# Transposing the normalised rows by DMA in place of TensorE, in a fused attention and FFN layer on eight cores

## What was changed

Each tile of y is transposed by one DMA of SyncE's queue, straight from its bf16 buffer to AT. TensorE's transposes and ScalarE's copies go. ScalarE casts tiles 0 to 3 in a row, then scales and casts tiles 4 to 7 in turn, all ahead of the first gate exponential; from tile 2 on each cast waits for the DMA that reads its buffer's previous tile. The loads of the FFN weights are cut into 16 pieces of 512 columns each.

```diff
 def tensor(t):
-        def y_transpose(tt, part, use):
...
-            for k in range(8):
-                ins = t.transpose(p(psT, k * 128, [1, 128]),
-                                  b(YB[tt % 2] + (part * 8 + k) * 128, [1, 128]),
-                                  b(IDB, [1, 128]))
-            ins.then_inc(s_yt, 1)
...
-                idx += 1
-                if 3 <= idx < 11:
-                    y_transpose((idx - 3) // 2, (idx - 3) % 2, idx - 3)
...
 def router(tt):
-            need((s_ye, 2 * tt + 2))
+            need((d_yt[tt], 16))
...
 def ffn(tt, oc, c0=0, w=512):
-            need((d_wt[oc], 16))
-            need((s_ye, 2 * tt + 2))
+            need((d_wt[oc], 256))
+            need((d_yt[tt], 16))
...
             ffn_low(tt, oc, ffn(tt, oc))
-            if idx < 7:
-                y_transpose(4 + (idx + 1) // 2, (idx + 1) % 2, 9 + idx)
...
 def scalar(s):
         def y_cast(tt):
             s.wait_ge(s_n1, N1_NO[tt])
             if tt >= 2:
-                s.wait_ge(s_yt, 2 * tt - 2)
+                s.wait_ge(d_yt[tt - 2], 16)
             s.activation(b(YB[tt % 2], [1, DM]), f(R1[tt], [1, DM]), ACT.Copy).then_inc(s_yb, 1)
-
-        def y_unload(tt, part):
-            s.wait_ge(s_yt, 2 * tt + part + 1)
-            s.activation(b(AT + part * 8192 + tt * 128, [1024, 8], [1, 128]),
-                         p(psT, 0, [128, 8], [1, 128]), ACT.Copy).then_inc(s_ye, 1)
...
+        for tt in range(4):
+            y_cast(tt)
+        for tt in range(4, 8):
+            scales(tt, tt + 1)
+            y_cast(tt)
...
 def gpsimd(g):
+        def load_wt(oc):
+            for q in range(16):
+                load(WT[oc] + 512 * q, wt_in, oc * 128, NI * 512, 512 * q, 512, d_wt[oc])
...
-            load(WT[oc + 1], wt_in, (oc + 1) * 128, NI * 512, 0, 8192, d_wt[oc + 1])
+            load_wt(oc + 1)
...
 def sync(y):
+        for tt in range(8):
+            y.wait_ge(s_yb, tt + 1)
+            y.dma_start_transpose(out=b(AT + tt * 128, [1024, 16], [1, 128]),
+                                  in_=b(YB[tt % 2], [1, DM])).then_inc(d_yt[tt], 16)
         for tt in range(7):
             y.wait_ge(s_n2v, tt + 1)
```

More of the change, by code:

```diff
@@ L213, in build_program @@
     d_r = [sem(f"d_r{t}") for t in range(8)]
+    d_yt = [sem(f"d_yt{t}") for t in range(8)]
     d_out = sem("d_out")
     s_proj, s_sc, s_tr, s_pv = sem("s_proj"), sem("s_sc"), sem("s_tr"), sem("s_pv")
-    s_wo, s_yt, s_rt, s_xt, s_ffn = (sem("s_wo"), sem("s_yt"), sem("s_rt"), sem("s_xt"),
-                                     sem("s_ffn"))
+    s_wo, s_rt, s_xt, s_ffn = sem("s_wo"), sem("s_rt"), sem("s_xt"), sem("s_ffn")
     s_par, s_flag, s_bm, s_rec, s_norm = (sem("s_par"), sem("s_flag"), sem("s_bm"),
@@ L230, in build_program @@
                                       sem("s_yb"))
-    s_ye, s_gex, s_se, s_n2s = sem("s_ye"), sem("s_gex"), sem("s_se"), sem("s_n2s")
+    s_gex, s_se, s_n2s = sem("s_gex"), sem("s_se"), sem("s_n2s")
     s_fill = sem("s_fill")
@@ L506, in tensor @@
             spare.append(k)
-        def y_transpose(tt, part, use):
[L509 to L513, removed]
-            for k in range(8):
-                ins = t.transpose(p(psT, k * 128, [1, 128]),
-                                  b(YB[tt % 2] + (part * 8 + k) * 128, [1, 128]),
-                                  b(IDB, [1, 128]))
-            ins.then_inc(s_yt, 1)
-        idx = 0
         for oc in range(4):
@@ L540, in router, with low_transpose @@
             spare.append(k)
-        def low_transpose(tt, before):
+        def low_transpose(tt):
             need((s_scx, tt + 1))
-            need(before)
+            need((s_se, tt) if tt else (s_at, 32))
             t.transpose(p(psT, 0, [1, 128]), b(SCX[tt % 4], [1, 128]),
@@ L568, in tensor @@
         on = [ffn(0, 0), ffn(1, 0)]
-        low_transpose(0, (s_ye, 8))
+        low_transpose(0)
         on.append(ffn(2, 0))
-        low_transpose(1, (s_se, 1))
+        low_transpose(1)
         on.append(ffn(3, 0))
         ffn_low(0, 0, on[0])
-        low_transpose(2, (s_se, 2))
+        low_transpose(2)
         on.append(ffn(0, 1))
         ffn_low(1, 0, on[1])
-        low_transpose(3, (s_se, 3))
+        low_transpose(3)
         on.append(ffn(1, 1))
@@ L580, in tensor @@
             ffn_low(*x, k)
-        need((s_se, 4))
-        y_transpose(4, 0, 8)
         rest = [(tt, oc) for oc in range(1, 4) for tt in range(4)][2:]
@@ L590, in tensor @@
             if idx >= 8:
-                low_transpose(idx - 4, (s_ye, 16) if idx == 8 else (s_se, idx - 4))
+                low_transpose(idx - 4)
         for oc in range(2):
             k = ffn(4, oc)
-            low_transpose(6 + oc, (s_se, 6 + oc))
+            low_transpose(6 + oc)
             ffn_low(4, oc, k)
@@ L1020, in scalar @@
             low_unload(tt)
-        y_unload(4, 0)
         rest = [(tt, oc) for oc in range(1, 4) for tt in range(4)][2:]
@@ L1025, in scalar @@
                 norm2(tt)
[L1026 to L1029, removed]
             if idx in (1, 3, 5, 7):
@@ L1131, in gpsimd @@
         g.wait_ge(s_at, 32)
-        load(WT[0], wt_in, 0, NI * 512, 0, 8192, d_wt[0])
+        load_wt(0)
         load(ART, ar_in, 0, NI * 136, 0, NI * 136, d_ar)
```

## The program it belongs to

```python
x = _layernorm(x + sliding_window_attention(x))   # 32 heads of 64, window 512, difference-of-Gaussians bias, sinks; @ Wo
# FFN: a dense layer plus the two best of eight low-rank experts
base = jnp.einsum('btd,od->bto', x, weight)                 # 2048 x 2048
logits = jnp.einsum('btd,ed->bte', x, router_w)             # 8 experts
topk_vals, topk_idx = jax.lax.top_k(softmax(logits), 2)     # normalised to w_dense
Ax = jnp.einsum('nd,erd->ner', x_flat, lora_A)              # rank 16
expert_out = jnp.einsum('ner,ne,eor->no', Ax, w_dense, lora_B) * SCALING
x = _layernorm(x + base + expert_out)
```

## The kernel as it stood

| | before |
|---|---|
| median of 3 runs | 894.43 us (893.16 to 895.51) |
| profiled execution | 894.23 us, span 892.5 us |
| TensorE busy | 823.8 us, 92% of the span |
| VectorE, ScalarE, GpSimd busy | 491.5, 451.3, 122.7 us |
| chain that ended last | TensorE 78%, DMA 8%, issue 5%, VectorE 4%, ScalarE 3% |

### One profiled run, no edit

One profiled execution on the slowest core, in us unless ns is written; L12 is line 12 of the kernel. 1 busy time (PEld: TensorE's weight loads), 2 busy tenths in 40 slices (PEclk: granted clock), 3 DMA queues, 4 the chain that ended last, 5 costly groups with the idle time before them and its releaser, 6 DMA issues.

```text
span 892.5 us, 17684 instructions; the slowest of 8 cores (887.3 to 892.5 us)
## 1 busy us (share of the span) xinstructions
PE 823.8 (92%) x5637; PEld 462.9 (52%) x5637; DVE 491.5 (55%) x1276; ACT 451.3 (51%) x993; POOL 122.7 (14%) x233
## 2 busy tenths in 40 slices
PE   3599999999999999999999999994699999998996
PEld 1354565565665665656556546552344455454443
DVE  2026656665666666566665656663365436556443
ACT  2145676776767767677767666662310432143101
POOL 7001301301301201211121050030000000000000
PEclk9889999999999999999999999998699999999998
DMA  9999879979789799599599699369419575002312
GB/s 124 161 172 141 111 111 129 102 135 144 88 148 125 82 153 116 90 151 133 91 156 121 93 160 165 84 123 206 79 46 206 121 149 95 1 1 115 122 48 95
DMA packets 150858, 104.74 MB, mean 117 GB/s; under 512 B 115024, under 2 KB 138576, under 8 KB 149232
## 3 DMA queue, kind: packets, MB, share of 16 engines
q0 software_dynamic: 32544, 53.52, 40.4%
q1 hardware_dynamic: 118224, 50.08, 32.2%
HBM read 117.53 MB, written 8.49 MB: 141 GB/s over the span
## 4 chain that ended last, share of the span: by engine, by line
PE 78%; DMA 8%; issue 5%; DVE 4%; ACT 3%; POOL 1%; DVEq 0%; SPq 0%; ACTq 0%; POOLq 0%
PE psS L345 11%; PE psS L554 9%; PE psS L373 9%; PE psP L373 8%; PE psS L399 8%; PE psP L358 7%; PE psP L345 5%; PE psS L436 5%; PE psT L466 4%; DMA sb<-xt 4%; DMA sb<-sb 4%; PE psT L452 3%; PE psS L358 3%; ACT sb L915 2%; PE psP L399 2%
## 5 line engine op out<-in xcount | busy, mean ns | idle before, releaser
L665 DVE CUSTOM_DVE_ANT_0 sb<-psS,sb 128x640 f32<-128x640 f32 x256 | 217.8, 883 | 182.5 <-PE psS L436 150.5
L915 ACT ACTIVATE sb<-sb 128x641 bf16<-128x641 f32 x256 | 211.5, 828 | 126.1 <-DVE sb L665 122.8
L345 PE MATMUL psS<-sb 128*128 128x512 bf16 x496 | 119.1, 383 | 1.5 <-DMA sb<-wk 1.0
L554 PE MATMUL psS<-sb 128*128 128x512 bf16 (+1 forms) x448 | 99.5, 375 | 0.0
L677 DVE TENSOR_SCALAR sb<-sb 128x640 bf16<-128x640 bf16 x256 | 88.7, 389 | 14.1 <-DVE sb L674 0.5
L399 PE MATMUL psS<-sb 128*128 128x512 bf16 x386 | 87.2, 379 | 0.1
L373 PE MATMUL psP<-sb 128*128 128x256 bf16 x736 | 86.6, 273 | 0.1
L373 PE MATMUL psS<-sb 128*128 128x256 bf16 x736 | 85.4, 273 | 0.6 <-DVE sb L665 0.4
L358 PE MATMUL psP<-sb 128*128 128x512 bf16 x368 | 83.8, 380 | 0.0
L345 PE MATMUL psP<-sb 128*128 128x512 bf16 x272 | 66.7, 386 | 15.1 <-DMA sb<-xt 15.1
L881 ACT ACTIVATE sb<-sb 128x512 f32<-128x512 f32 (+2 forms) x192 | 76.1, 469 | 7.9 <-DMA sb<-gscr 7.9
(11 more groups left out here) (114 smaller groups left out, 815.0 us busy)
## 6 DMA issues: line engine op xcount, KB each, us to landing
sb<-gscr SPq DMA_DIRECT2D x32, 320.0 KB, 11.5
sb<-wt POOLq DMA_DIRECT2D x4, 2048.0 KB, 15.3
sb<-wv POOLq DMA_DIRECT2D x56, 128.0 KB, 7.7
sb<-wk POOLq DMA_DIRECT2D x56, 128.0 KB, 10.4
sb<-wq POOLq DMA_DIRECT2D x56, 128.0 KB, 9.9
y<-sb SPq DMA_DIRECT2D x14, 512.0 KB, 3.3
sb<-xt POOLq DMA_DIRECT2D x12, 512.0 KB, 39.9
sb<-wo POOLq DMA_DIRECT2D x12, 512.0 KB, 25.5
```

The source lines that it names most:

```text
L345: ins = t.matmul(bank(k, [1, 512]), b(WK[a % 2] + i * 128, [1, 128]), b(XT[c] + i * 512, [1, 512]), start=(i == 0), stop=(i == NI - 1))
L554: t.matmul(bank(k, [1, w]), b(AT + i * 1024 + tt * 128, [1, 128]), b(WT[oc] + i * 512 + c0, [1, w]), start=(i == 0), stop=False)
L665: v.tensor_tensor_reduce(out=f(SX[hh], [1, 640]), in0=p(psS[hh], T1 if c % 2 else T0, [1, 640]), in1=f(table, [1, 640]), scale=1.0, scalar ...
L915: s.activation(b(pslot(u, hh), [1, 641]), f(SX[hh], [1, 641]), ACT.Exp, bias=f(st + 4 * hh + 2, [1, 1]), scale=-1.0, accum_out=f(st + 8 + ...
```

## A guess before measuring

The prediction took TensorE to bound the touched stages: -7.2 us of transposes + 4 us of gate delay = -3.2 us, perhaps another microsecond from waits that close up; 890.5 us, range 885 to 901.

## Timing with the edit

The kernel needs nearly the same time, 0.31% more.

| | before | after |
|---|---|---|
| median of 13 runs each | 893.91 us (893.16 to 895.51) | 896.74 us (894.88 to 898.78) |
| ratio, 95% interval | | 1.0031 (1.0023 to 1.0040) |
| profiled execution, span | 894.23, 892.5 us | 896.31, 894.8 us |
| TensorE busy | 823.8 us | 811.6 us |

The kernel became slower by 2.8 us, although TensorE had less to do. Its busy time fell by 12 us in this trace, but 79 of the 5,509 matmul records of the kernel after are missing there; in the trace of the first experiment, where none is missing, TensorE is busy for 816.8 us, 7.0 us less than before.

The account below looks back on a forecast made before the run.

Parts of the forecast that it names:

- TensorE is relieved of 16 x 0.45 = 7.2 us of transposes, all on its path: Projection and FFN on TensorE: 16 groups of eight transposes go, 7.2 us saved, half in each stage.
- The casts of tiles 6 and 7 hold up the gates: ScalarE: with two buffers these casts wait for the transposes of tiles 4 and 5, ahead of the gate exponentials; 4 us.
- With 8 us a transpose, tile 4 lands near 751: DMA transposes of tiles 4 and 5: landing near 751 and 756, so the gate exponential comes some 4 us late.
- Which wait binds: ScalarE ahead of the gates: cast of tile 7 waits for tile 5's transpose and ends near 758; exponential 4 us late.
- near 756: DMA transpose of tile 5: its forecast landing time, at 8 us a transpose.
- Scaling the 640-column transpose by its width: DMA transpose of 2048 columns: scaled by 3.2, 3.9 us to issue; landing 5 to 8 us quiet, 13 beside weight loads.
- The strongest case against the forecast: Tiles 4 and 5 beside the last weight load: 13 us each in turn, exponential 14 us after 757.1, near 901 us.
- The weight pieces arrive long before their use: FFN weight loads cut into pieces: claimed to land well before they are needed; no time was added for them.

Follow-up runs that it names:

- the first experiment: The changed kernel with the casts of tiles 6 and 7 moved behind the gate exponentials and small low-rank copies; ratio 0.9921 to the kernel before.

## Afterwards

### Why the prediction was wrong

The main cause: the cast of tile 6, which stands on ScalarE ahead of the last norm1 scale and the gate exponentials, waits 9.7 us for the DMA transpose of tile 4, and that transpose takes 14.3 us because the last FFN weight load shares the DMA with it. TensorE then stands idle for 7.2 us at a place where it had not waited. With the casts of tiles 6 and 7 moved behind the gates, and nothing else, the ratio to the kernel before went from 1.0031 to 0.9921, though the transpose still took 13.8 us. With only the weight load held back the transpose landed in 4.3 us, and the ratio was 0.9941.

The small transposes named here are those of the low-rank factors, one per tile; TensorE does them between FFN groups, and they wait for the gates. The delay of the gates is read from the start of the router to the second small transpose: 15.57 us before, 24.93 us after.

- **TensorE is relieved of 16 x 0.45 = 7.2 us of transposes, all on its path: right.** The projection of tiles 4 to 7, from its first group to the router, went from 750.39 - 691.56 = 58.83 us to 745.97 - 690.72 = 55.25 us, the 3.6 us that eight groups of 0.45 us make. In the FFN the stretch behind the second small transpose became 2.6 us shorter, of the other 3.6; a slower clock, below, took 1.5 us back (the second small transpose of tiles 4 to 7 to the third: 828.19 - 824.47 = 3.72 us before, 831.07 - 825.81 = 5.26 us after), and the span ended 0.6 us sooner behind the start of its last ScalarE instruction (892.5 - 887.07 = 5.4 us before, 894.8 - 889.95 = 4.9 us after). With the wait on ScalarE taken away the kernel gained 7.1 us.
- **The casts of tiles 6 and 7 hold up the gates: right, and the one mechanism that mattered.** The prediction named both the two buffers and the order on ScalarE, and said that TensorE already waits there.
- **"With 8 us a transpose, tile 4 lands near 751": the step that failed.** The prediction allowed 5 to 8 us to landing for a quiet DMA and 13 us beside weight loads, and in its main case priced tile 4 as if the DMA were quiet. Tile 4 landed at 742.1 + 14.3 = 756.4 us; with the 13 us it would have been put at 755.8. The first gate exponential was forecast 4 us behind 753.5 us and came at 762.28, 8.8 us behind. The term of the sum that was mis-sized is this delay: set at 4 us, it measured 24.93 - 15.57 = 9.4 us. The forecast was -7.2 + 4 = -3.2 us and 890.5 us in all; with 9.4 the sum is +2.2, and with the 1.5 us of the slower clock +3.7, less the 0.6 us at the end and the 0.8 us by which this core began the projection earlier: 2.3 us, the difference between the two profiled spans (2.8 us between the medians).
- **Which wait binds: not as forecast.** The prediction let the cast of tile 7 wait for the transpose of tile 5 (its "near 756" is a microsecond more than its own terms give: the cast of tile 5 began at 748.50 before, and 748.50 - 3.6 + 1.9 + 8 = 754.8). Tile 5, issued at 749.9 us, landed 8.1 us later, and the cast of tile 7, at 760.46, waited for norm1 instead. All of the wait for a DMA was that of tile 6 for tile 4.
- **Scaling the 640-column transpose by its width: wrong both ways.** With no weight load beside it, one of 2048 columns took 1.3 to 2.0 us to issue and 4.2 to 4.5 us to land, not 3.9 and 5 to 8. Beside the load even the 13 us given as the upper end were passed. The trace of before had the warning: the longest of the 640-column transposes took 10.1 us to issue and 34.6 us to land, against medians of 1.2 and 4.2 us.
- **The strongest case against the forecast, that tiles 4 and 5 share the DMA with the last weight load, need 13 us each, one after the other, and bring 901 us: right in kind.** Tile 4 was that late; tile 5 was not, so the time stayed below. Its 901 was also too low for what it assumed: 14 us after 757.1 is 17.6 us after 753.5, and 894.4 - 7.2 + 17.6 = 904.8 us, above the range that was given. The trace of before held what should have given this case more weight, the last weight load, issued at 737.3 us. Even moved 3.6 us earlier it would be under way until about 748.5 us, over a transpose that starts near 742 us:

```profile
L1041 POOL DMA_DIRECT2D sb<-wt x1: 527/527/527, 737.3 to 737.3; - x1
DMA to landing us min/median/max: 14.8/14.8/14.8
```

- **"The weight pieces arrive long before their use": true, and beside the point.** The cut of the loads also decides how long the transposes beside them can take. With the loads whole again the transposes of tiles 2 and 4 landed after 72.3 and 38.1 us on the slowest core, and the profiled execution took 923.7 us.

On the slowest core, from 690 to 800 us, the queue of the weight loads moved 7.84 MB in 7,716 packets with the pieces and 6.98 MB in 629 packets with whole loads. The same transpose of 2048 columns landed in 4.3 us with no load beside it, in 14.3 us beside the pieces and in 38.1 us beside the whole load. The Trainium skill, page "DMA: Bandwidth & Descriptors", section "Queues, rings and completion order", states that each DMA engine goes round its queues by whole packets, finishing one packet before it turns to the next queue. These three times agree with that in direction; that the other cores of the execution with whole loads needed 6.4 to 26.3 us shows that packet size alone does not set the time.

### What to carry to other kernels

When work moves from a busy engine to a DMA, price its latency beside the transfers that run in that very stretch, not at the median of another stretch, and then look at what stands behind the instruction that waits for it in its engine's order. Here the saving was real (7.1 us), and one wait in the wrong place of ScalarE's order turned it into a loss of 2.8 us. Either cure is a few lines: put the instructions that wait for the DMA behind the ones that the critical engine needs, or start the large load after the small urgent one.

### What the hardware showed that was not expected

A transpose and a weight load slow each other by more than their sizes suggest: a tile of 128 x 2048 in bf16 has 0.5 MB, a load 2 MB. On the slowest core whole loads that had taken 14.8 and 15.9 us with no transposes beside them took 45.6 and 49.4 us with them, and the transposes went from 4.3 to between 38 and 72 us. On core 4 of the same execution, with the same program, the loads took 13.0 and 15.1 us and the transpose of tile 4 took 6.4 us. Cut into pieces of 512 columns, the load left the transpose at 9.9 to 14.3 us on all cores.

The issue of a DMA transpose is held up too: 1.3 us with no load beside it, 7.7 us beside the pieces and 34.1 us beside a whole load. The next transpose in the queue starts only then: the one of tile 4 was issued at 742.1 us for 7.7 us, that of tile 5 at 749.9 us, although its cast had ended at 746.3.

On the slowest core the granted clock of TensorE fell after a wait of 2.39 us ahead of the second small transpose of tiles 4 to 7 (825.81 us). The FFN group behind it took 5.30 us where 3.62 is usual, and the same group took 5.16 and 5.30 us on the slowest cores of the two faster kernels. Before, the waits there were 1.36 and 0.90 us, with a router and two FFN groups between them, and that group took 3.61 us. The windows of the kernel after, 771 to 811, 811 to 826 and 826 to 840 us (busy time of each engine, then granted clock, DMA share and GB/s), show it: 1.00, that is 2.4 GHz, and 0.88 in the last, which mixes in some time at 1.2 GHz.

```profile
771.00:811.00 40.00, 39.74 (x218) 19.71 (x222) 22.09 (x65) 1.73 (x6) 0.00 (x0) 1.00 0.00 1
811.00:826.00 15.00, 12.56 (x71) 6.18 (x71) 10.37 (x30) 5.68 (x11) 0.00 (x0) 1.00 0.37 146
826.00:840.00 14.00, 13.95 (x59) 6.04 (x59) 5.03 (x10) 2.45 (x6) 0.00 (x0) 0.88 0.37 145
```

The wait alone does not bring the slow clock, though. All eight cores of the three kernels wait 2.38 to 2.41 us there, and the group behind it took over 5 us on six cores after the change, on three with the last casts behind the gates and on one with the last load held back; on the others it took 3.61 us. In the kernel with the load held back, a wait of 2.65 to 2.68 us ahead of an earlier small transpose (762.78 us on the slowest core) was followed by a slow group on four of the eight cores. Before the change, with 0.89 to 0.90 us there, no core shows it. What decides it stays open.
